# A router product with tokens on the partitions, an earlier load of the down weights, and attention steps placed anew

**Profiler page.** How to read it: one execution, slowest core, us unless ns; L and a number is a source line. 1 busy time by engine, 2 the same in 40 slices (tenths; PEclk the granted TensorE clock), 3 DMA queues, 4 the chain that set the end, 5 groups by cost and what they waited for, 6 DMA issues and landing times.

```text
span 610.0 us, 8072 instructions
## 1 busy us (share of the span) xinstructions
PE 518.7 (85%) x2408; PEld 405.3 (66%) x2408; DVE 410.6 (67%) x1249; ACT 261.2 (43%) x467; POOL 108.8 (18%) x133
## 2 busy tenths in 40 slices
PE   2844368999669999999999999899998999999981
PEld 1423144587546576887678787688876789999870
DVE  6786834679886689896387894432746766676346
ACT  4720345525446424167531334511252656666304
POOL 1510002300001405001405000031005024444300
PEclk9986778999879999999999999899998999999997
DMA  8950100001020003021001010010109524444264
GB/s 295 364 181 0 34 1 1 0 1 35 1 69 1 0 2 105 1 69 35 0 1 70 2 34 9 27 40 32 35 13 244 168 65 138 122 125 124 87 250 138
DMA packets 29548, 44.52 MB, mean 73 GB/s; under 512 B 3083, under 2 KB 24203, under 8 KB 29163
## 3 DMA queue, kind: packets, MB, share of 16 engines
q1 hardware_dynamic: 24515, 33.07, 17.5%
q0 software_dynamic: 3408, 9.38, 4.2%
q10 hardware_dynamic: 1584, 1.57, 0.9%
HBM read 27.67 MB, written 16.34 MB: 72 GB/s over the span
## 4 chain that ended last, share of the span: by engine, by line
PE 57%; DVE 28%; ACT 7%; DMA 4%; issue 3%; POOL 0%; ACTq 0%; POOLq 0%; SPq 0%; DVEq 0%
PE psum L783 12%; PE psum L742 9%; PE psum L744 9%; PE psum L743 9%; PE psum L809 4%; PE psum L752 3%; PE psum L858 2%; DMA RDNR<-rdn 2%; DVE XC L1235 2%; DVE rt L1021 1%; DVE rt L1022 1%; PE psum L953 1%; PE psum L936 1%; ACT QKV L582 1%; PE psum L844 1%
## 5 line engine op out<-in xcount | busy, mean ns | idle before, releaser
L647 ACT ACTIVATE SM<-psum 128x512 f32<-128x512 f32 (+1 forms) x56 | 33.2, 595 | 120.9 <-PE psum L744 95.6
L1361 DVE TENSOR_TENSOR SM<-SM,psum 128x512 f32<-128x512 f32 (+1 forms) x56 | 38.2, 682 | 39.5 <-ACT SM L647 36.5
L523 POOL DMA_INDIRECT x_dispatched<-XN,dest x32 | 31.8, 994 | 164.3 <-DVE XN L1429 155.7
L783 PE MATMUL psum<-WOU,SM 128*128 128x256 f32 x256 | 60.4, 380 | 0.6 <-DVE SM L1361 0.6
L783 PEld LDWEIGHTS psum<-WOU,SM 128*128 128x128 f32 x256 | 48.0, 189 | 12.0 <-issue 3.3
L514 POOL TENSOR_TENSOR OG<-QKV,hvec 128x256 f32<-128x256 f32 x16 | 13.4, 838 | 232.9 <-ACT IG L589 219.4
L809 PE MATMUL psum<-WQKV,HT 128*128 128x512 f32 (+1 forms) x128 | 47.6, 521 | 6.5 <-ACT QKV L582 3.1
L532 POOL DMA_INDIRECT y_routed<-GO,g_dest x39 | 37.8, 968 | 66.5 <-ACT GO L717 66.2
L783 PE MATMUL psum<-SDN,SM 128*128 128x256 f32 (+1 forms) x192 | 45.2, 384 | 0.0
L809 PEld LDWEIGHTS psum<-WQKV,HT 128*128 128x128 f32 x128 | 24.9, 201 | 28.1 <-issue 21.7
L783 PEld LDWEIGHTS psum<-SDN,SM 128*128 128x128 f32 (+1 forms) x192 | 36.3, 192 | 6.8 <-issue 1.0
(11 more groups left out here) (288 smaller groups left out, 1318.0 us busy)
## 6 DMA issues: line engine op xcount, KB each, us to landing
XG<-x_dispatched SPq DMA_DIRECT2D x39, 130.0 KB, 2.6
YF<-y_routed SPq DMA_DIRECT2D x4, 1024.0 KB, 8.9
RUPR<-rup SPq DMA_DIRECT2D x1, 2816.0 KB
X<-x SPq DMA_DIRECT2D x4, 512.0 KB, 6.7
x_after_attention<-X SPq DMA_DIRECT2D x4, 512.0 KB, 2.9
QKV<-x ACTq DMA_DIRECT2D x3, 512.0 KB, 3.5
y_shared<-SH SPq DMA_DIRECT2D x3, 512.0 KB, 2.9
SHF<-y_shared SPq DMA_DIRECT2D x1, 1536.0 KB, 18.8
```

The source lines that it names most:

```text
L523: nc.gpsimd.indirect_dma_start(XD[:, :], bass.IndirectOffsetOnAxis(dest[:, i, old + j:old + j + 1], 0), XN[:, j, :], None).then_inc(dispat ...
L647: nc.scalar.activation(SM[0:rows, g % 3, 0:tb], p_pair(n)[0][0:rows, 0:tb], ACT.Silu).then_inc(silu_ready, 1)
L783: last = nc.tensor.matmul(p_down[:, j // 2, (j % 2) * D:(j % 2 + 1) * D], SM[0:rows, g % 3, j * P:(j + 1) * P], weight[0:rows, m, :], star ...
L1361: nc.vector.tensor_tensor(SM[0:rows, g % 3, 0:tb], SM[0:rows, g % 3, 0:tb], value_rows(n, rows)[:, 0:tb], ALU.mult).then_inc(hid_ready, 1)
```

**Old kernel.**

| | before |
|---|---|
| median of three runs | 617.3 us |
| the profiled execution, its time | 611.74 us |
| its span | 610.0 us |
| TensorE busy | 518.7 us (85%) |
| VectorE busy | 410.6 us (67%) |
| ScalarE busy | 261.2 us (43%) |
| GpSimd busy | 108.8 us (18%) |
| chain that ended last | PE 57%, DVE 28%, ACT 7%, DMA 4%, issue 3% |

**Task.**

```python
def ffn(x, router_w, w_gate, w_up, w_down, sw_gate, sw_up, sw_down, shared_gate_w):   # E = 8, I = 176, SI = 704
    shared = (silu(x @ sw_gate) * (x @ sw_up)) @ sw_down
    probs = softmax(x @ router_w.T)                       # 8 logits for each token
    top_w, top_i = top_k(probs, 2)
    top_w = top_w / top_w.sum(-1, keepdims=True)
    h = silu(einsum('th,ehi->eti', x, w_gate)) * einsum('th,ehi->eti', x, w_up)
    routed = einsum('eth,te->th', einsum('eti,eih->eth', h, w_down), combine(top_w, top_i))
    return routed + sigmoid(x @ shared_gate_w)[:, None] * shared

x = x + layernorm(attention_and_mlp(layernorm(x)))
x = x + layernorm(ffn(layernorm(x), ...))
```

**Change tried.** The router's weights get ten columns instead of 128 and become the moving operand: for each tile of 128 tokens and each half of the features, TensorE takes the tokens as the stationary operand. The logits come out with tokens on the partitions, so ScalarE's copy and TensorE's transposes (the step logit) are gone, and VectorE reads them from PSUM. The small weights have SBUF of their own, so both loads of routed weights are issued at the start, without waits. The tables PLACE have new numbers on all four engines (of them only TensorE's are shown).

```diff
--- before.py
+++ after.py
@@ -39,7 +39,7 @@
 FSTART = [sum(FIN[:g]) for g in range(len(FIN) + 1)]
 QUARTER = NT // 4
 RW = E + 1
-RP = P
+RP = RW + 1
 EPS = 1e-5
 
 F32, F32R, I32 = mybir.dt.float32, mybir.dt.float32r, mybir.dt.int32
@@ -91,8 +91,8 @@
         elif b == 0:
             order += [s for part in norms.values() for s in part]
         if b < NB - 1:
-            order += [("xt", b, 0), ("route", b, 0), ("logit", b, 0), ("choose", b, 0)]
-    route = {4: [("xt", b, 0)], 5: [("route", b, 0)], 6: [("logit", b, 0), ("choose", b, 0), ("choose", b, 1)], 7: [("choose", b, 2)],
+            order += [("xt", b, 0), ("route", b, 0), ("choose", b, 0)]
+    route = {4: [("xt", b, 0)], 5: [("route", b, 0), ("choose", b, 0)], 6: [("choose", b, 1)], 7: [("choose", b, 2)],
              8: [("rank", b, 0), ("choose", b, 3)]}
     order += weave(shared(b - 1), {**norms, **route})
     tail = {0: [("table", b, 0), ("table", b, 1)], 1: [("table", b, 2), ("rsplit", b, 0)], 2: [("rsplit", b, 1), ("rsplit", b, 2)],
@@ -108,57 +108,49 @@
...
     "pe": [
         [0, 0, 0, 0, 0, 0, 0, 0, 0, 0, 0, 0, 0, 0, 0, 0, 0, 0, 0, 0, 0, 0, 0, 0, 0, 0, 0,
          0, 0, 0, 0, 0, 0, 0, 0, 0, 0, 0, 0, 0, 0, 0, 0, 0, 0, 0, 0],
-        [0, 0, 0, 0, 0, 0, 0, 0, 0, 0, 0, 0, 0, 0, 0, 0, 0, 0, 0, 0, 0, 0, 0, 0, 0, 0, 0,
-         0, 0, 0, 0, 0, 0, 0, 0, 0, 0, 0, 0, 0, 0, 0, 0, 0, 0, 0, 0],
-        [0, 1, 1, 1, 1, 1, 1, 2, 2, 2, 2, 3, 3, 3, 3, 3, 5, 5, 5, 5, 8, 8, 8, 9, 9, 10, 12,
-         14, 14, 14, 14, 16, 20, 20, 20, 20, 21, 22, 22, 23, 23, 24, 26, 27, 28, 28, 28],
-        [28, 28, 29, 31, 31, 31, 31, 31, 32, 33, 34, 34, 35, 35, 35, 36, 37, 37, 38, 38, 38, 38, 40, 40, 40, 40, 40,
-         41, 42, 52, 52, 52, 52, 52, 53, 53, 55, 58, 58, 60, 60, 61, 62, 62, 62, 62, 62],
-        [63, 64, 65, 65, 68, 69, 71, 71, 71, 74, 74, 74, 75, 75, 75, 75, 76, 80, 84, 84, 84, 84, 84, 84, 84, 84, 89,
-         89, 89, 89, 91, 93, 99, 99, 99, 99, 100, 100, 100, 102, 106, 106, 175, 175, 175, 175, 175],
+        [0, 0, 1, 1, 1, 1, 1, 1, 2, 2, 2, 2, 3, 3, 3, 5, 5, 5, 5, 5, 6, 6, 8, 12, 14, 14, 14,
+         15, 17, 17, 17, 17, 18, 19, 20, 20, 20, 20, 21, 22, 23, 24, 24, 24, 24, 24, 24],
+        [24, 28, 28, 28, 28, 29, 30, 30, 31, 32, 33, 34, 34, 34, 34, 34, 36, 36, 37, 37, 37, 39, 39, 40, 42, 42, 45,
+         46, 46, 47, 51, 51, 51, 52, 54, 55, 55, 57, 57, 57, 59, 59, 61, 61, 61, 61, 61],
+        [63, 64, 64, 64, 66, 68, 68, 69, 69, 71, 71, 73, 73, 73, 75, 75, 75, 78, 78, 78, 80, 80, 82, 84, 84, 84, 86,
+         86, 88, 88, 89, 89, 89, 89, 93, 93, 93, 93, 98, 98, 103, 103, 165, 165, 165, 165, 165],
     ],
...
 def steps(engine):
 
-    attention = [(PLACE[engine][b + 1][i], s[0], b + (s in AHEAD), s[1]) for b in range(-1, NB)
+    attention = [(PLACE[engine][b][i] if b >= 0 else 0, s[0], b + (s in AHEAD), s[1]) for b in range(-1, NB)
                  for i, s in enumerate(ATTENTION) if 0 <= b + (s in AHEAD) < NB]
     for n, step in enumerate(ORDER):
         while attention and attention[0][0] <= n:
@@ -228,10 +220,6 @@
         hi["sup"] = sb("supH", shapes["sup"], F32R)
         WOU, SDN, SM = sb("WOU", [P, FM, D]), sb("SDN", [P, SMN, D]), sb("SM", [P, 3, TB])
         with ExitStack() as first_names:
-            wr, wg16, wmean, _, wgx = (first_names.enter_context(nc.sbuf_tensor(k, s, F32)) for k, s in (
-                ("wr", [P, C, RP]), ("wg16", [P, C, HEADS]), ("wmean", [P, C, HEADS]),
-                ("under_rupr", [P, E * C * GU - C * (RP + 2 * HEADS)]), ("wgx", [P, C, D])))
-        with ExitStack() as first_names:
             RUPR = first_names.enter_context(nc.sbuf_tensor("RUPR", [P, E, C, GU], F32))
             RDNR = first_names.enter_context(nc.sbuf_tensor("RDNR", [EK, E, EC, D], F32))
         with ExitStack() as last_names:
@@ -244,7 +232,9 @@
         hva, hrs, hrt = (sb(k, [P, 2, J]) for k in ("hva", "hrs", "hrt"))
         vec = sb("vec", [P, C, NVEC])
         hvec = sb("hvec", [P, 4, HD])
-        wrH, wrL = sb("wrH", [P, C, RP], F32R), sb("wrL", [P, C, RP], F32R)
+        wr, wrH, wrL = sb("wr", [P, C, RP]), sb("wrH", [P, C, RP], F32R), sb("wrL", [P, C, RP], F32R)
+        wg16, wgx = sb("wg16", [P, C, HEADS]), sb("wgx", [P, C, D])
+        wmean = sb("wmean", [P, C, HEADS])
 
         st, mv = sb("st", [P, J, 6]), sb("mv", [P, J, 2])
         est, emv = sb("est", [P, J, 6]), sb("emv", [P, J, 2])
@@ -268,7 +258,6 @@
 
         XTH, XTL = sb("XTH", [P, C, TB], F32R), sb("XTL", [P, C, TB], F32R)
         XN, SH = sb("XN", [P, J, XW]), sb("SH", [P, J, D])
-        LGT = SH[:, :, :].rearrange("p j d -> p (j d)")[0:RW, 0:TB]
 
         before, ones = sb("before", [P, P]), sb("ones", [P, P])
         tok2, base0 = sb("tok2", [P, NT]), sb("base0", [P, E])
@@ -313,8 +302,8 @@
             sem, ("y0_ready", "wo_psum", "hr_ready", "ln2_stats", "hn2_ready", "h2_psum", "h2_copied", "h2_hi", "h2_lo"))
 
         up_psum, silu_ready, hid_ready, hid_used, mlp_read = map(sem, ("up_psum", "silu_ready", "hid_ready", "hid_used", "mlp_read"))
-        x2_stats, xn_ready, xt_psum, xt_hi, xt_lo, rt_psum, rt_turned, rt_kept, rt_copied = map(
-            sem, ("x2_stats", "xn_ready", "xt_psum", "xt_hi", "xt_lo", "rt_psum", "rt_turned", "rt_kept", "rt_copied"))
+        x2_stats, xn_ready, xt_psum, xt_hi, xt_lo, rt_psum, rt_copied = map(
+            sem, ("x2_stats", "xn_ready", "xt_psum", "xt_hi", "xt_lo", "rt_psum", "rt_copied"))
 
         lmax_ready, exp_ready, picked, rank_psum, shared_gate = map(
             sem, ("lmax_ready", "exp_ready", "picked", "rank_psum", "shared_gate"))
@@ -430,9 +419,8 @@
             load_x(1)
             sp.dma_start(raw["sup"][:, :, :], sup).then_inc(w_in["sup"], 16)
             sp.dma_start(SDN[:, :, :], sdn).then_inc(w_in["sdn"], 16)
-            sp.wait_ge(wr_lo, 1)
-            sp.wait_ge(wg_ready, 1)
             sp.dma_start(RUPR[:, :, :, :], rup).then_inc(w_in["routed"], 16)
+            sp.dma_start(RDNR[:, :, :, :], rdn).then_inc(w_in["routed"], 16)
             sp.wait_ge(pad_ready, 1)
             for e in range(E + 1):
                 sp.dma_start(XD[e * CAP:e * CAP + P, :], XN[:, 0, :]).then_inc(pads_kept, 16)
@@ -448,7 +436,6 @@
                     sp.dma_start(tiles(SS, b - 1), SH[:, 0:TILES[b - 1], :]).then_inc(sh_kept, 16)
 
             sp.wait_ge(up_psum, done("mup", NB - 1, FM - 1))
-            sp.dma_start(RDNR[:, :, :, :], rdn).then_inc(w_in["routed"], 16)
             sp.wait_ge(x2_kept, 16 * NB)
             sp.wait_ge(sh_kept, 16 * (NB - 1))
             sp.dma_start(XF[:, :, :], XS[0:START[NB - 2] * P, :].rearrange("(j p) d -> p j d", p=P)).then_inc(xf_in, 16)
@@ -662,11 +649,6 @@
                         act.wait_ge(up_psum, done("hid", b - 1, SMN - 1))
                     for c in range(C):
                         nc.scalar.activation(token_parts(b)[0][:, c, 0:tb], p_token(b)[:, c, 0:tb], ACT.Copy).then_inc(xt_hi, 1)
-                if stage == "route":
-                    act.wait_ge(rt_psum, b + 1)
-                    if b > 0:
-                        act.wait_ge(sh_kept, 16 * b if b < NB - 1 else 16 * (b - 1))
-                    nc.scalar.activation(LGT[:, 0:tb], p_token(b)[0:RW, 0, 0:tb], ACT.Copy).then_inc(rt_kept, 1)
                 if (stage, m) == ("choose", 0):
                     act.wait_ge(lmax_ready, b + 1)
                     nc.scalar.activation(ex[:, 0:nj, :], ex[:, 0:nj, :], ACT.Exp).then_inc(exp_ready, 1)
@@ -886,15 +868,12 @@
                     if b == 0:
                         pe.wait_ge(wr_lo, 1)
                     part_h, part_l = token_parts(b)
-                    for c in range(C):
-                        last = mm3(p_token(b)[:, 0, 0:tb], wrH[:, c, :], wrL[:, c, :], part_h[:, c, 0:tb], part_l[:, c, 0:tb],
-                                   c == 0, c == C - 1)
+                    for j in range(nj):
+                        t = slice(j * P, (j + 1) * P)
+                        for c in range(C):
+                            last = mm3(p_token(b)[:, 0, j * RP:(j + 1) * RP], part_h[:, c, t], part_l[:, c, t], wrH[:, c, :], wrL[:, c, :],
+                                       c == 0, c == C - 1)
                     last.then_inc(rt_psum, 1)
-                if stage == "logit":
-                    pe.wait_ge(rt_kept, b + 1)
-                    for j in range(nj):
-                        last = nc.tensor.transpose(p_token(b)[:, 1, j * RW:(j + 1) * RW], LGT[:, j * P:(j + 1) * P], ident[0:RW, 0:RW])
-                    last.then_inc(rt_turned, 1)
                 if stage == "hid":
                     if b == 0 and m == 0:
                         pe.wait_ge(w_lo, W_SHARED)
@@ -1389,9 +1368,9 @@
                         dve.wait_ge(xt_hi, C * b + c + 1)
                         part_h, part_l = (t[:, c, 0:tb] for t in token_parts(b))
                         nc.vector.tensor_tensor(part_l, p_token(b)[:, c, 0:tb], f32(part_h), ALU.subtract).then_inc(xt_lo, 1)
-                if stage == "logit":
```

(5 more changed lines are left out.)

**Estimate beforehand.** Around the router TensorE bounds later blocks, VectorE and ScalarE hand-overs earlier ones; 392 to 456 us is nearly all TensorE. +1 - 3.2 - 0.3, about -2.5 us from 617.3, gives 614.8 us, range 606 to 624.

**After the run.** New time over old: 1.0065, so slower.

The changed kernel took 619.43 us, the median of six runs (618.31 to 620.9), against 615.97 us for the kernel before (611.74 to 617.9). The ratio is 1.0065, with a 95% interval of 1.0038 to 1.0094: slower by 0.65%, 4.0 us by the ratio and 3.5 us between the medians. The two traces therefore lie 7.5 us apart, more than the medians, and a part of that difference is not the change's.

A forecast was written before the change was run, and what follows sets the result against it.

The forecast's parts named there:

- The router product's own work: Routers of four blocks: 24 ten-column products add 0.8 us of TensorE work per block, less 2.3 us idle; +1 us.
- The load of the routed experts' down weights: Between 456 and 470 us: issuing it at the start removes two TensorE waits; -3.2 us.
- The new placement of the attention steps: All engines, through the blocks: a few microseconds either way possible, put at zero with a wide band.
- The 0.3 us for smaller router weights at the start: Start of the kernel: smaller router weights save perhaps 0.3 us.
- The strongest way to the other side: Routers: weight loads bind products at 0.19 us, +11 us, ending near 623 us; slower by over 1% had chance 0.30.

**Why the prediction was wrong.**

Forecast were 614.8 us and a gain of 2.5 us from the median; the kernel became slower, by 0.65% (1.0038 to 1.0094), at 619.43 us.

The main cause is TensorE's clock at the router products. With the router product alone changed, the kernel took 1.0101 of the time before (1.0029 to 1.0174), and in its trace the four routers added 3.9, 1.6, 3.2 and 0.6 us. With the same 24 products of the same pitch, but 128 columns moved instead of ten, they added 2.3, -0.1, 0.3 and 0.6 us, and the ratio was 1.0021 (0.9983 to 1.0059). The difference, 4.0 us in the medians and about 6 us in the two traces, is time at 1.2 GHz: of the router's own products in block 2, and of the work behind the routers of blocks 0 to 2.

**The router product's own work.** The prediction counted 0.8 us more of TensorE's work in each block, less 2.3 us of waiting that goes, +1 us in all. It had the pitch, the time from one product to the next, from the rank product, 0.109 us, and it came out at 0.11 us in blocks 1 and 3, where the clock was full. In block 1 the router takes 2.70 us instead of 2.76, so the wait for ScalarE's copy, as forecast, pays for the longer product. The step that failed is the "+1 us" for the whole: it was worked out at the full clock for all four blocks. In blocks 0 and 2 the products run at 1.2 GHz and follow each other by 0.213 us, 5.1 us for 24, where six wide ones take 0.43 us each, 2.6 us. There the router alone is longer: in block 0 it is 5.1 us up to the next work, against 3.9 us before with the copy and the transposes. The Trainium skill, "TensorE: Matmul & The Clock Gate", § LDWEIGHTS (loading the stationary operand), gives about 107 ns for a load of 128 columns, whatever the contraction; the 0.11 us at full clock agrees with that, and 0.213 us at 1.2 GHz is twice as much. That 10, 64 and 128 moving columns have the same pitch points the same way, to the weight load as what sets it.

**The clock of the work behind the router, not in the sum at all.** This is the larger part of what failed. Behind the ten-column products in block 1 the clock fell from 2.4 to 1.2 GHz and eight QKV products took 4.46 us instead of 2.85. In block 0 eight QKV products ran at 1.2 GHz, 5.47 us against 2.74 before, and in block 2 twelve wide products of the next MLP step did (0.43 us from one to the next instead of 0.23). The kernel was at 1.2 GHz in those places though TensorE's row of busy time was full. The Trainium skill, same page, § Part 1: The HAM clock gate (the "warmup" mystery), says that "the default state is throttled, and activity releases the throttle". The runs agree, and show a case in which a row without gaps was not enough: with the router product alone changed, TensorE was filled from 181.2 us on in block 0, and its clock stayed at 1.2 GHz until about 192 us. With 128 columns moved from 181.25 us on, after the same clock and at the same pitch, it was full at about 189 us; in block 2 it was full at 390 us instead of 397 us. Block 1 is less clear: the clock fell there in three traces with ten columns, but with the old placement put back in the changed kernel it stayed at 1.00 behind the same ten-column products, which ran 2.6 us later.

**The load of the routed experts' down weights, -3.2 us for issuing it at the start.** Wrong in size: all of TensorE's waiting in that stretch was put down to the load. The stretch had 3.2 us of such waits in the trace before and 2.3 us in the one after. The 2.3 us remain because VectorE goes through its list in order there, and its operations on the table of the groups stand ahead of the shared expert's multiplication, with or without the load. With the load put back late in the changed kernel, the ratio was 1.0070 against 1.0065, the waits were 3.0 us, and the routed experts' first product came 0.9 us later behind block 3's rank product. That 13.4 us of a transfer stood in the chain meant little: TensorE had work under it.

**The new placement of the attention steps, put at 0 with a wide band.** Borne out as far as the runs tell: alone it gave 1.0014 (0.9971 to 1.0057), and undoing it in the changed kernel gave 1.0079 against 1.0065. The 0.3 us for smaller router weights at the start were not tested.

**The strongest way to the other side.** The prediction named products bound by their weight loads, at 0.19 us each at full clock, for 623 us. The equal pitch bears out the binding, but not the price: it was 0.11 us at full clock, and 0.213 us only where the clock was 1.2 GHz. That this path named the right side was in part luck: it had no step for the clock.

What stays open: with the new placement alone and the wide product, the clock was low for as long in block 2 as it was with ten columns, and in one of four traces with ten columns it did not fall in block 1. So the columns are one condition and not the only one, and no run held the moment of the products fixed in blocks 1 and 2. How much each block loses differs from one execution to the next, so the sums from single traces (9.3 us for the router alone, 7.5 us between before and after) are larger than the 5.5 and 3.5 us between the medians. They were taken against the fastest execution of the kernel before.

**What to carry to other kernels.**

Price a run of small products by two things: the pitch, which here was 0.11 us at full clock however few columns moved, and what TensorE's clock is for the work behind the run; the second is read from the granted clock and from the first wide products after it, block by block, and in more than one trace. Filling the moving operand with zeros up to the number of columns at which the pitch still holds cost nothing here: with 128 columns the median was 4 us below that with ten. A transfer in the chain is worth only the waits of the engine that sets the end: of 12.7 us here, 0.7 us.

**What the runs showed of the hardware.**

- TensorE's clock went from 2.4 to 1.2 GHz behind 2.7 us of gapless ten-column products (block 1, granted clock 1.00, then 0.64 and 0.51 in stretches of 2 us with the router product alone), with no idle time before it. So it was in three of four traces with ten columns; in the fourth, and with 64 and with 128 columns, it stayed at 1.00.
- At 1.2 GHz in block 0, with 24 products started at 181.20 and 181.25 us and wide ones behind them, the clock was full again at about 192 us with ten moving columns and at about 189 us with 128 (granted clock 0.50 and 0.80 from 188 to 190 us, 0.50 and 1.00 from 190 to 192 us).
- Products with float32r operands and 10, 64 and 128 moving columns follow each other equally fast, 0.11 us at 2.4 GHz. At 1.2 GHz, in block 0, it is 0.213 us with 10 and with 64 columns and 0.215 us with 128: the pitch doubles where the granted clock halves.
- The kernel before, unchanged, took 612.28 to 621.68 us over the 25 runs of one comparison. Its mean granted clock was 0.942 in the fastest and 0.927 in the slowest of them, so a difference of half a per cent between kernels needs many runs; the steps in the traces tell where the time goes, and one trace does not tell how much.
